# Decoder layer: eight instead of seven key tiles of the attention weights transposed by DMA, and the order of the halves' work changed

**Trace summary.** One profiled execution on the slowest core, in us unless ns is written; L12 is line 12 of the kernel. 1 busy time (PEld: TensorE's weight loads), 2 busy tenths in 40 slices (PEclk: granted clock), 3 DMA queues, 4 the chain that ended last, 5 costly groups with the idle time before them and its releaser, 6 DMA issues.

```text
span 2414.6 us, 46127 instructions
## 1 busy us (share of the span) xinstructions
PE 2368.8 (98%) x12414; PEld 1661.2 (69%) x12414; DVE 1896.5 (79%) x3219; ACT 1601.2 (66%) x3248; POOL 1556.4 (64%) x1429
## 2 busy tenths in 40 slices
PE   9999999999999999999999999999999999998998
PEld 8878888888888887555555555555555555556787
DVE  5899999996865436778888888888878888885764
ACT  3187777777652556777777878787787777874221
POOL 0077877877640235877877777777777877756552
PEclk9999999999999999999999999999999999999999
DMA  6334434434364446878777777878787777769663
GB/s 232 118 104 122 129 97 121 130 99 119 119 201 136 144 148 203 188 168 185 172 188 170 189 178 187 189 171 189 171 196 182 175 189 173 189 138 298 200 193 99
DMA packets 773631, 398.45 MB, mean 165 GB/s; under 512 B 493264, under 2 KB 728912, under 8 KB 773552
## 3 DMA queue, kind: packets, MB, share of 16 engines
q1 hardware_dynamic: 773552, 397.52, 63.2%
HBM read 183.85 MB, written 96.11 MB: 116 GB/s over the span
## 4 chain that ended last, share of the span: by engine, by line
PE 73%; POOL 8%; issue 7%; DMA 4%; ACT 3%; SPq 2%; DVE 2%; POOLq 0%; ACTq 0%; DVEq 0%
PE banks L206 20%; PE banks L208 20%; PE banks L207 20%; PE banks L2586 6%; PE banks L1137 4%; POOL v_sb L830 2%; SPq L2196 1%; POOL rstd L810 1%; ACT k_sb L914 1%; PE banks L436 1%; ACT square L904 1%; DMA pT_dma<-halves 1%; POOL s_lo L827 1%; POOL c_lo L802 1%; POOL u L830 1%
## 5 line engine op out<-in xcount | busy, mean ns | idle before, releaser
L1058 DVE TENSOR_SCALAR_CACHE_REDUCE flags<-abs_s,thr 128x1376 bf16<-128x1376 f32 x256 | 403.7, 1643 | 1.1
L2521 DVE TENSOR_TENSOR pT_lo<-banks,pT_hi 128x512 f16<-128x512 f32 (+1 forms) x384 | 258.4, 685 | 170.6 <-ACT pT_hi L2440 169.3
L206 PE MATMUL banks<-k_hi,q_hi 128*128 128x416 f16 (+1 forms) x1024 | 340.5, 333 | 1.1 <-DVE t_half L2481 1.1
L208 PE MATMUL banks<-k_hi,q_lo 128*128 128x416 f16 (+1 forms) x1024 | 340.5, 332 | 0.0
L207 PE MATMUL banks<-k_lo,q_hi 128*128 128x416 f16 (+1 forms) x1024 | 340.5, 332 | 0.0
L2440 ACT CAST pT_hi<-banks 128x512 f16<-128x512 f32 x384 | 218.1, 584 | 155.0 <-PE banks L2586 153.4
L2481 DVE CUSTOM_DVE_ANT_0 p_odd<-banks,minus_mask,guard_scalars 128x832 f32<-128x832 f32 x256 | 266.1, 1076 | 0.3 <-issue 0.3
L2481 DVE CUSTOM_DVE_ANT_0 p_even<-banks,minus_mask,guard_scalars 128x832 f32<-128x832 f32 x256 | 266.0, 1076 | 0.0
L2411 ACT ACTIVATE p_even<-p_even,t_min 128x1601 f32<-128x1601 f32 x128 | 209.4, 1636 | 4.4 <-DVE t_min L2485 1.4
L2411 ACT ACTIVATE p_odd<-p_odd,t_min 128x1601 f32<-128x1601 f32 x128 | 209.1, 1634 | 1.3 <-DVE t_min L2485 0.4
L914 ACT ACTIVATE k_sb<-banks,rstd 128x128 f32<-128x128 f32 x392 | 106.7, 384 | 111.6 <-POOL rstd L810 111.6
(11 more groups left out here) (287 smaller groups left out, 6687.5 us busy)
## 6 DMA issues: line engine op xcount, KB each, us to landing
raw<-keys SPq DMA_DIRECT2D x32, 800.5 KB, 4.5
keys<-kT_sb SPq DMA_DIRECT2D x50, 512.0 KB, 4.7
values<-v_sb SPq DMA_DIRECT2D x50, 512.0 KB, 3.0
raw<-values SPq DMA_DIRECT2D x32, 768.0 KB
queries<-qT_sb SPq DMA_DIRECT2D x64, 256.0 KB, 2.7
raw<-queries SPq DMA_DIRECT2D x32, 512.0 KB, 5.2
r_sb<-query_roots SPq DMA_DIRECT2D x32, 512.0 KB, 6.4
attended<-o_sb SPq DMA_DIRECT2D x128, 128.0 KB, 1.9
```

The source lines that it names most:

```text
L206: pe.matmul(out, a_hi, b_hi, start=start, stop=False)
L208: return pe.matmul(out, a_lo, b_hi, start=False, stop=stop)
L1058: bits.done(dve.tensor_scalar(flags[:, tt % 2], abs_s[:, tt], thr[:, tt:tt + 1].bitcast(F32), 0.0, ALU.is_lt, ALU.add, accum_out=out[:, tt ...
L2521: dve.tensor_tensor(pT_lo[r, m % RING], t_bank(m)[r], pT_hi[r, m % RING], ALU.subtract).then_inc(pT_lo_done, 1)
```

**Timings so far.**

- time, median of 3 runs: 2413.64 us (2413.25 to 2417.11)
- time of the profiled execution: 2416.38 us, span 2414.6 us
- TensorE (PE) busy: 2368.8 us, 98%
- VectorE (DVE) busy: 1896.5 us, 79%
- ScalarE (ACT) busy: 1601.2 us, 66%
- GpSimd (POOL) busy: 1556.4 us, 64%
- DMA queue q1, share of 16 engines: 63.2%
- chain that ended last: PE 73%, POOL 8%, issue 7%, DMA 4%

**Task.**

```python
q = _rmsnorm(q, q_norm_w)
k = jnp.repeat(k, GROUPS, axis=1)
v = jnp.repeat(v, GROUPS, axis=1)
k = _rmsnorm(k, k_norm_w)
scale = 1.0 / np.sqrt(HD)
scores = jnp.einsum('bhqd,bhkd->bhqk', q, k) * scale
scores = scores + attention_mask[:, :, :, :kv_len]
probs = jax.nn.softmax(scores.astype(jnp.float32), axis=-1).astype(q.dtype)
out = jnp.einsum('bhqk,bhkd->bhqd', probs, v)
out = out.transpose(0, 2, 1, 3).reshape(bsz, q_len, H * HD)
return out @ Wo.T
```

**Patch.** Eight key tiles go by DMA and five are turned by TensorE. The buffers for the halves and the DMA-turned tiles grow by an eighth tile, the positions of the TensorE tiles become 0, 1, 2, 3 and 8, and the first DMA tile stands at position 4 instead of 3. The short tile is turned at position 0 instead of 5, and VectorE takes its difference before the low half of row tile zero. The score product of position 9 moves to 10. The high half of row tile three is cast by ScalarE at position 11, behind the cast of a turned tile, instead of at position 8; GpSimd repeats the tail of row tile three before its low half. To make room the output stage has two buffers of inverse sums instead of three, and VectorE instead of GpSimd scales the tiles there.

```diff
--- before.py
+++ after.py
@@ -1963,16 +1963,19 @@
     RING = 4
     BODY = 4
     TRIPS = UNITS // BODY
-    ND = 7
+    ND = 8
     NP = NT - ND
     DW = ND * P
-    P_AT = (0, 1, 2, 5, 8, 11)
-    P_TILES = (7, 8, 9, 12, 10, 11)
+    P_AT = (0, 1, 2, 3, 8)
+    P_TILES = (8, 9, 10, 12, 11)
     TAIL_AT = P_TILES.index(NT - 1)
     D_AT = [pos for pos in range(NT) if pos not in P_AT]
-    AT = {0: 1, 3: 2, 6: 3, 9: 0}
-    TURN_AT = {2: 3, 5: 4, 8: 5, 10: 0, 11: 1, 12: 2}
-    assert NP * BODY % RING == 0 and NP * BODY % TB == 0 and KP == NT * P and len(P_AT) == NP
+    AT = {0: 1, 3: 2, 6: 3, 10: 0}
+    TURN_AT = {0: 3, 5: 4, 10: 0, 11: 1, 12: 2}
+    EXP_AT = {2: 1, 5: 2, 8: 3}
+    HI_AT = {2: 1, 11: 3}
+    FREES_BANK = (NP - TB, NP - TB, NP, TB, TB)
+    assert NP * BODY % RING == 0 and NP == 5 and TB == 3 and KP == NT * P and len(P_AT) == NP
 
     ends = [0, KP, KP + NT * HD, KP + NT * HD + 2 * QW]
     k_raw, v_raw = (raw[:, a:b] for a, b in zip(ends[:2], ends[1:3]))
@@ -1995,7 +1998,7 @@
     pT_lo = chip.at("pT_lo", [P, RING, QW], 15744, F16)
     halves = [chip.at(f"halves{s}", [P, 2 * DW], 44160 + DW * s, F16) for s in range(2)]
     pT_dma = [chip.at(f"pT_dma{s}", [P, 2 * ND, QW], place, F16) for s, place in enumerate((46976, 16768))]
-    o_sb = chip.at("o_sb", [P, 2, QW], 20352)
+    o_sb = chip.at("o_sb", [P, 2, QW], 20864)
     t_min = chip.small("t_min", [P, 2 * QT])
     t_half = chip.small("t_half", [P, 2, 2 * QT])
     p_sum = chip.small("p_sum", [P, 2 * QT])
@@ -2003,9 +2006,9 @@
     p_invT = chip.small("p_invT", [P, 32])
     low_rows = chip.small("low_rows", [P, 2])
 
-    def t_bank(m):
-
-        return psum[:, SB + m % TB, :]
+    def t_bank(n):
+
+        return psum[:, SB + n % TB, :]
 
     mask_in, k_in, q_in, v_in = (sem(name) for name in ("consts_in", "k_in", "q_in", "v_in"))
     scaled, v_scaled = sem("q_scaled"), sem("down_done")
@@ -2374,8 +2377,8 @@
                 split_body_lo(pool, *v_item(i, u), 0)
                 split_body_lo(pool, *v_item(i, u), 1)
             if pos == 9 and after:
+                repeat_tail(pool, i, u + 1, 3)
                 halves_lo_pool(pool, i, u + 1, 3)
-                repeat_tail(pool, i, u + 1, 3)
             if pos == 11 and splits_v(i, u):
                 split_tail(pool, *v_item(i, u))
             if pos == 11 and first_trip(i):
@@ -2437,7 +2440,7 @@
             m, step = NP * u + n, turn_step(i, u, n)
             act.wait_ge(pT_done, done(step))
             act.wait_ge(pv_done, done(pv_before(i, u, n)))
-            act.copy(pT_hi[:, m % RING], t_bank(m)).then_inc(pT_hi_act, 1)
+            act.copy(pT_hi[:, m % RING], t_bank(n)).then_inc(pT_hi_act, 1)
             if n == TAIL_AT:
                 for k, (to, at) in enumerate(((slice(96, 128), slice(32, 64)), (slice(96, 97), slice(64, 65)))):
                     act.wait_ge(pT_hi_act, done(scalar_step(i, u, n) + k))
@@ -2447,12 +2450,12 @@
             after = exists(i, u + 1)
             if pos in TURN_AT and exists(i, turn(u, pos)[0]):
                 split_p(i, *turn(u, pos))
-            if pos in (2, 5, 8) and after:
-                exp(act, i, u + 1, TURN_AT[pos] - 2)
+            if pos in EXP_AT and after:
+                exp(act, i, u + 1, EXP_AT[pos])
             if pos == NT - 1 and exists(i, u + 2):
                 exp(act, i, u + 2, 0)
-            if pos in (2, 8) and after:
-                halves_hi_act(act, i, u + 1, TURN_AT[pos] - 2)
+            if pos in HI_AT and after:
+                halves_hi_act(act, i, u + 1, HI_AT[pos])
             if pos == 0 and splits_kq(i, u):
                 split_kq_hi(act, *kq_item(i, u), 0)
                 split_kq_hi(act, *kq_item(i, u), 1)
@@ -2518,7 +2521,7 @@
             m, step = NP * u + n, turn_step(i, u, n)
             dve.wait_ge(pT_hi_act, done(scalar_step(i, u, n)))
             r = slice(0, 96 if n == TAIL_AT else P)
-            dve.tensor_tensor(pT_lo[r, m % RING], t_bank(m)[r], pT_hi[r, m % RING], ALU.subtract).then_inc(pT_lo_done, 1)
+            dve.tensor_tensor(pT_lo[r, m % RING], t_bank(n)[r], pT_hi[r, m % RING], ALU.subtract).then_inc(pT_lo_done, 1)
 
         def invert(i, u):
             n = QT * (u % 2)
@@ -2542,10 +2545,10 @@
                 subtract_mask(dve, i, *scored(u, pos))
             if pos == 3:
                 invert(i, u)
+            if pos in TURN_AT and exists(i, turn(u, pos)[0]):
+                split_p(i, *turn(u, pos))
             if pos in (0, 6) and after:
                 halves_lo_dve(dve, i, u + 1, 0 if pos == 0 else 2)
-            if pos in TURN_AT and exists(i, turn(u, pos)[0]):
-                split_p(i, *turn(u, pos))
 
         split_kq_lo(dve, 1, 1, 2)
         for n in range(3):
@@ -2576,14 +2579,14 @@
 
     def tensor(pe):
         def transpose_p(i, u, n):
-            m, step, kt = NP * u + n, turn_step(i, u, n), P_TILES[n]
+            step, kt = turn_step(i, u, n), P_TILES[n]
             if n == 0:
                 pe.wait_ge(e_done, done(tile(i, u, QT - 1)))
             if n == TAIL_AT:
                 pe.wait_ge(tail_done, done(tile(i, u, QT - 1)))
-            pe.wait_ge(pT_lo_done, done(step - TB))
+            pe.wait_ge(pT_lo_done, done(step - FREES_BANK[n]))
             for j in range(QT):
-                last = pe.transpose(t_bank(m)[:, P * j:P * (j + 1)], p_sb[u % 2][:, j, P * kt:P * (kt + 1)], ident)
+                last = pe.transpose(t_bank(n)[:, P * j:P * (j + 1)], p_sb[u % 2][:, j, P * kt:P * (kt + 1)], ident)
             last.then_inc(pT_done, 1)
 
         def weigh_values(i, u, pos):
@@ -2669,11 +2672,11 @@
     LEAD = RING - 1
     EARLY = {(-2, 6): 0, (-1, 3): 1, (-1, 6): 2}
     EARLY_LOADS = (2, 6, 10)
-    EARLY_SCALED = {(-2, 4): 0, (-1, 1): 1, (-1, 5): 2}
+    EARLY_SCALED = {(-2, 4): 0, (-2, 8): 1, (-1, 1): 2}
     AHEAD_O = LEAD + 2
-    IR = 3
+    IR = 2
     w_raw = raw[:, 0:WR * 2 * D].rearrange("p (r h n) -> p r h n", r=WR, h=2)
-    inv_b = chip.at("inv_b", [P, IR, W], 50560)
+    inv_b = chip.at("inv_b", [P, IR, W], 51072)
     o_raw = raw[:, WR * 2 * D:WR * 2 * D + OR * W].rearrange("p (r n) -> p r n", r=OR)
     QUAD_AT = (AT_C, AT_C + 8 * D, AT_ABS, AT_ABS + 8 * D, AT_ABS + 16 * D, 25088, 25088 + 8 * D, 25088 + 16 * D)
     w_hi = [chip.at(f"wo_hi{c}", [P, 4, D], QUAD_AT[c], F32R) for c in range(QUADS)]
@@ -2767,7 +2770,7 @@
             load_w(sp, FIRST_AT[u, pos])
             load_o(sp, FIRST_AT[u, pos])
             load_inverse(sp, FIRST_AT[u, pos])
-        if (u, pos) == (3, 0):
+        if (u, pos) == (3, 1):
             load_o(sp, WR)
             load_inverse(sp, WR)
 
@@ -2816,20 +2819,17 @@
             pool.tensor_tensor(rstd[:, k, t:t + 1], mv[:, k, t, 1:2], chip.minus_half[:, 0:1], ALU.pow
                                ).then_inc(rstd_done[k], 1)
 
-        scale_o(pool, len(EARLY))
         for n in SLOTS:
-            if len(EARLY) < n + AHEAD_O < STEPS:
-                scale_o(pool, n + AHEAD_O)
             for t in range(TT):
                 if phase(n, t) == SUM:
                     root(0, t)
                 if phase(n, t) == EXPERT:
                     root(1, t)
 
-    def scale_o(pool, n):
-        pool.wait_ge(o_in[n % OR], 16 * (n // OR + 1))
-        pool.wait_ge(inv_in[n % IR], 16 * (n // IR + 2))
-        pool.tensor_tensor(o_raw[:, n % OR], o_raw[:, n % OR], inv_b[:, n % IR], ALU.mult).then_inc(o_scaled, 1)
+    def scale_o(eng, n):
+        eng.wait_ge(o_in[n % OR], 16 * (n // OR + 1))
+        eng.wait_ge(inv_in[n % IR], 16 * (n // IR + 2))
+        eng.tensor_tensor(o_raw[:, n % OR], o_raw[:, n % OR], inv_b[:, n % IR], ALU.mult).then_inc(o_scaled, 1)
 
     def split_hi(act, n):
         if n < JOINT:
@@ -2913,8 +2913,12 @@
 
         dve.wait_ge(consts, 4 + E)
         dve.wait_ge(o_lo_done, len(EARLY))
+        for n in range(len(EARLY), AHEAD_O + 1):
+            scale_o(dve, n)
         wait_attention_stored(dve, chip)
         for n in SLOTS:
+            if 0 < n < STEPS - AHEAD_O:
+                scale_o(dve, n + AHEAD_O)
             if len(EARLY) <= n + LEAD < STEPS:
                 split_lo(dve, n + LEAD)
             for t in range(TT):
```

**Predicted.** The prediction took TensorE to bound the attention loop. From 2413.6 us it took 27.5 us for turns saved and added 3 us for passes that miss, giving 2389 us, range 2383 to 2412.

**After the run.** The edit cost 0.76% of the run time.

The changed kernel took 2432.9 us (2431.71 to 2436.28, 4 runs) against 2415.1 us for the kernel before in the same measurement: 1.0076 times as long, 95% interval 1.0058 to 1.0093. It is 17.8 us slower.

A forecast was written before the change was run, and what follows sets the result against it.

The forecast's parts named there:

- the saving: Attention loop: one key tile a pass off TensorE's turns, 0.43 us in each of 64 passes, 27.5 us in all.
- TensorE bounds the loop: Attention loop, 1700 to 2000 us: TensorE busy 299.37 of 300 us, its 1737 matmuls making 19.2 us a pass.
- The price of a turn: TensorE in the attention loop: a group of four turns holds the next product back by 0.43 us.
- all on the path while nothing else becomes late: Attention loop: the whole 27.5 us saved on TensorE over 64 passes was to shorten the kernel's time.
- GpSimd's extra work: Attention loop: two casts and two subtractions a pass over eight tiles, 0.81 us more, about 15.6 of 18.8 us.
- the date of row tile three: Attention loop: its halves land some 4.4 us after the pass's first product, needed at about 5.1 us, fitting by 0.7 us.
- The 3 us given back for passes that miss: Attention loop: 3 us added to the forecast for passes in which row tile three lands too late.
- The transposing DMAs carry a seventh more: Attention loop: the DMAs that turn key tiles carry eight tiles instead of seven; no time was put on it.
- The output stage: Behind the attention loop: moving the scaling to VectorE was counted as zero, within 3 us.
- The way to the other side: Attention loop: GpSimd's order slips, a late low half costs 64 waits of 0.6 us (38 us), 2424 us; chance of slower 0.16.

**Why the prediction was wrong.**

The forecast was 2389 us, 1% faster; the kernel took 2432.9 us, 0.76% longer than before.

The main cause: the eighth tile made the transposing DMAs and the work on the halves an eighth tile wider, and with that width row tile three lands too late for TensorE. Its halves come at the end of a chain: the transposing DMAs of row tile one land and free a buffer, ScalarE casts row tile three's high half into it, GpSimd makes the low half, and SyncE issues its DMA, behind which in the same queue come the output store, row tile zero, the loads, the inverse sums and row tile one again. In the changed kernel TensorE waits for a landing 31 times in some 56 passes, 16.1 us in all. Three runs with parts of the width left out show it. The transposing DMAs cut back to seven tiles gave 2415.6 us and left 3.1 us of those waits. The casts and differences cut back to seven gave 2414.6 us and left 9.0 us. Both gave 2396.9 us and left 0.2 us. The widths cost 36 us together: about half in the DMAs, half on the three engines that make the halves.

In the kernel before, with three of four turns of one tile left out and nothing else changed, TensorE had 21 us less to do and the kernel got only 7.8 us faster (2407.5 us). So in the old order the saving would not have been paid out either, but for another reason: VectorE was late with the low half of a turned tile in 12 of 56 passes, and TensorE waited for no landing.

That the chain closes round from pass to pass and sets the pass time by its length is an argument from the order of the queue and the waits. No run shows it by itself.

Point by point:

1. That TensorE bounds the loop was read from 299.37 busy us of 300. It was true and not enough: a full engine says nothing on how far behind the next bound is. The kernel before had a row that gave a warning: ScalarE's cast sat idle for 2.57 us until row tile one's DMA had landed, and such a wait came in nearly every pass (80.0 us in 54 waits). With the four stores of the inverse sums issued behind row tile one that kernel took 2427.9 us, 0.39% more than without, so its queue had little slack.
2. The price of a turn was right. Four turns were put at 0.43 us, and undisturbed passes went from 18.95 to 18.51 us. The error is in the words "all on the path while nothing else becomes late": something did.
3. GpSimd's extra work was put at 0.81 us a pass. It was 805.25/1000 of 19.23 us against 767.52/1000 of 19.11 us, 15.5 against 14.7 us, so the size was right. As load it doesn't matter: with 1.7 us taken off another piece of GpSimd's work in every second pass the kernel took 2431.3 us. What remains is the 0.25 us by which its one subtraction in the chain got longer, the cast's 0.10 us, and whatever the other halves' work adds; these were counted as fitting in idle time, and together they cost 16.2 us of the loop.
4. The step that failed is the date of row tile three. Its cast was put 2.8 us ahead of the pass's first product, from the place in the program alone, and its landing 0.7 us ahead of its use. In a long pass of the trace it started 0.95 us ahead, since it first waited 1.31 us for row tile one's DMAs, and the product that needs the landing waited 0.62 us. The 3 us given back for passes that miss compare with 16.1 us of waits for a landing, 31 of them in some 56 passes. A place in the program gives the earliest time, and the wait for the buffer gave the time.
5. "The transposing DMAs carry a seventh more" had no price. By the traces it was about 15 us of 16 engines' time a pass before (share 0.78 of 19.11 us) and 16.3 us after (0.85 of 19.23). A quarter of a microsecond a pass came through to the time, 15.4 us of the loop.
6. The output stage was counted as zero within 3 us. Its part alone, put on the kernel before, cost 4.9 us: TensorE's wait for VectorE's low halves of the weights grew from 2.1 to 11.6 us, and is 11.1 us in the changed kernel.
7. The way to the other side, a late low half at 0.6 us in each pass and 2424 us, named the right place and nearly the size of a wait, but gave it to GpSimd's order of work and put it in every pass. The measured chain has the DMA engines for half of it, and the waits for a landing came 31 times in some 56 passes.

The new order of the work (short tile turned at 0, the cast behind that of tile eleven) isn't what made it slow: with both widths at seven tiles this order gave 18.68 us a pass, below the 18.96 us that the old order held with the turns left out. One of its moves fits what the traces show: with the turned tiles at their new positions, VectorE takes the difference for the pass's last turned tile at position 5, ahead of its subtraction for row tile two, and not at position 8 behind it. TensorE's waits for such differences, 8.8 us in the old order with the turns left out, are 0.4 us there. No run tried that move alone.

What stays open is how much of the widths' share on the engines is the cast and subtraction in the chain and how much the other halves' work; they were cut together. So is whether an order of SyncE's queue exists that holds eight tiles: two were tried, with the four stores behind row tile one (2456.7 us) and with the loads behind it (2465.7 us), and both were slower.

On the collision of loads and transposing DMAs: when row tile one was issued right behind the loads, ScalarE's cast got its buffer 9.7 us after the first load, and 9.45 us when it was issued 3.9 us behind. Issuing earlier gained nothing. The Trainium skill, "DMA: Bandwidth & Descriptors", section "Queues, rings and completion order", says that each DMA engine consumes the descriptors of one sequencer's ring in the order of the ring; the trace agrees, with these two times.

**What to carry to other kernels.**

When the bounding engine is full, look for the next bound before you price a saving: list who waits, in every pass, for a buffer to come free or a DMA to land, and follow that wait to the full engine. Work moved from the full engine to such a chain can cost its own duration each pass, however idle the engines in it look in a busy table. The cheapest test is to take the saving alone, with the work left out and nothing moved, and see how much of it the time shows. Then read from the trace what the full engine waited for in that run, since it need not be the chain that you had in mind.

**What the runs showed of the hardware that was not expected.**

A transposing DMA of 128 x 1024 float16 (262 KB) keeps all 16 DMA engines busy. In windows of one microsecond of the changed kernel in which only these run the share is 0.9 to 1.1 at 169 to 209 GB/s; where the loads of keys and queries run it is 1.0 at 397 GB/s. One row with loads, then three with transposing DMAs (length, busy PE, PEld, DVE, ACT, POOL, clock, DMA share, GB/s):

```profile
1608.00:1609.00 1.00, 1.00 (x7) 0.49 (x6) 0.83 (x3) 0.48 (x2) 1.00 (x2) 1.00 1.00 397
1615.00:1616.00 1.00, 1.00 (x8) 0.61 (x7) 0.05 (x1) 1.00 (x2) 0.00 (x0) 1.00 1.11 209
1616.00:1617.00 1.00, 1.00 (x8) 0.69 (x7) 0.47 (x1) 1.00 (x3) 0.90 (x1) 1.00 0.93 184
1617.00:1618.00 1.00, 1.00 (x7) 0.49 (x5) 1.00 (x2) 1.00 (x2) 1.00 (x1) 1.00 0.89 169
```

The byte counts of the rows make it half the speed of the loads. The Trainium skill, "Advanced Engine Details and Errata", section "X-Bar Transpose (TRN2)", has "TRN2 transpose DMAs are as fast as regular DMAs" and expects 350 to 400 GB/s; the measurement decides here, and at 1.25 to 1.35 us for 262 KB these came to about 200 GB/s. As SyncE issues one in 1.24 us, the issue alone would hold them near that rate. But with each of them an eighth narrower the engines' busy time fell from 16.3 to 15.0 us a pass (share 0.79 of 18.99 us), which makes about 1.35 us of all engines for 262 KB, an estimate.

Its issue takes SyncE's queue 1.25 us in the median, against 0.4 us for a plain load. Behind the loads it takes longer: up to 3.07 us in the changed kernel, and up to 4.65 us with the four stores moved behind row tile one.

VectorE and GpSimd got in each other's way. In the kernel before and in the one with three turns left out, VectorE's subtraction for row tile two and GpSimd's low half of the queries start within 0.01 us of each other in every fourth pass (in one of the 14 such passes of each trace, from 1080 to 2150 us, 0.2 us apart). Either VectorE took 1.09 us and GpSimd 3.08 us, or VectorE took 3.09 us (2.85 us where it started later) and GpSimd 2.13 us, as if one ran behind the other. The second outcome came 5 times in the kernel before and 12 times in the other, and each time TensorE waited for VectorE's next result. What decides between the two isn't shown.
